# Two sums for the experts' results: even experts scatter into a buffer of their own, merged at the end

## The chip, the cores and the metric

One core of a Trainium2 chip. The metric is the device time of one execution in microseconds (us), lower is better. One execution was also profiled; all rows below come from it.

## The reference

```
x: (4, 512, 512)            # 2048 tokens of 512 channels
r = x; k = v = fside
base = bidirectional_wkv(r, k, v, w, u, cond)      # a forward and a backward scan over the 512 tokens
logits = base @ gate_w.T                           # 32 experts in 8 groups
pick 4 groups, then 4 experts a token; weights = score / sum * 2.5
# each expert takes its first 256 tokens (CAP), the rest are dropped
h = relu(xe @ up_w[e].T)**2                        # 512 -> 256
ye = h @ down_w[e].T                               # 256 -> 512
routed[token] += weight * ye[slot]                 # up to 4 experts add into one token's row
shared = relu(base @ shared_up_w.T)**2 @ shared_down_w.T   # 512 -> 1024 -> 512
return x + routed + shared
```

All values are float32.

## The kernel before

The kernel is written engine by engine; each engine has its own program, and semaphores order them. Products are done in three float32r passes (a high and a low part of each operand), so each piece of weights or activations is first split: ScalarE makes the high part, VectorE the low part.

The work has two stages. In the first (to about 320 us), 16 tiles (4 batches of 512 tokens by 4 blocks of 128 channels) go through the scans, then the router, then the shared expert; its result plus x is written to the rows of `out`. The normalised tokens go to `token_rows` in HBM, 544 floats a row: 512 channels and the 32 weights of the token. VectorE makes two tables of row numbers, `t_gather` and `t_scatter` (128 partitions by 2 columns an expert).

In the second stage the 32 experts go through one after the other, 256 slots (2 halves of 128) each. For expert e: SyncE loads `upT` and `downT` (512 KB each, four buffers deep, `work`); GpSimd gathers the 256 rows with two indirect DMAs into `flat_or_gathered` (four buffers); TensorE transposes them (`turn_expert`, 16 matmuls), multiplies up (24) and down (12); ScalarE scales the result by the slot's weight into `y` (two experts deep; it waits for the scatter of e-2); and GpSimd adds the rows into `out` with two indirect DMAs with `compute_op=add`. Empty slots point at 256 dummy rows behind the 2048 real ones. SyncE zeroes these dummy rows once, from `hq` (`h_square`), which ScalarE overwrites in its first `post`, after a wait for `s_zst`.

As two experts may add into one token's row, scatters run one after the other: `add_result` waits on `s_sc[(u - 1) % 2]` for the scatter of expert e-1. GpSimd's program in the second stage is a hardware loop of four experts a turn, `step(e)`: `gather(e + 3)`, then `add_result(e - 1)`. In a loop the position in the tables is a register, so each index pair is first copied to a fixed place (`copy_index`, to `gather_index` or `scatter_index`, two deep); a gather therefore also waits for the landing of the gather two experts earlier, whose indices lie in the same place. `sdn` (`shared_down`, two buffers of 128 by 8 by 512 floats) holds the shared expert's down weights and isn't used in the second stage.

Of the kernel before, what the change touches and what calls it, by code (L numbers as in the profile page):

```python
# [34 lines left out]
EXP_KLIM = 10686474581524.463  # L35
RAW = 4


def adaln_moe_kernel(nc, xT, kT, xrow, cond, wdec, ubon, gateT, bias, upT, downT, supT, sdownT, out):
    rows = nc.dram_tensor("token_rows", [NTOK, ROW], FP, kind="Internal").ap()  # L40

    ctx = ExitStack()
    with ctx:
# [102 lines left out]
        lsel = oa[:, 0, :, :].rearrange("p g (a b) -> p g a b", a=8)  # L146
        gi = sb("gather_index", [P, 2, NS], I32)
        si = sb("scatter_index", [P, 2, NS], I32)
        wx = sb("slot_weight", [P, RAW, NS])
# [39 lines left out]
        s_sc = [sem("s_scattered0"), sem("s_scattered1")]  # L189
        s_ix = sem("s_index_copied")  # L190

        s_go = sem("s_indirect_may_go")

        NT = B * NC
# [77 lines left out]
        def _(sp):  # L272
# [37 lines left out]
            for s in range(B + 1):  # L310
# [8 lines left out]
                if s == 0:  # L319
                    sp.wait_ge(s_zero, 1)  # L320
                    sp.dma_start(out[NTOK:NTOK + CAP, :].rearrange("(h p) c -> p h c", h=NS),
                                 hq[:, :, :]).then_inc(s_zst, 16)
                if s >= 1:
                    rows_of_x(s - 1)
                    if s == B:
                        results_of(s - 1)
# [9 lines left out]
            with sp.Fori(1, E // RAW) as i:  # L336
                for u in range(RAW):
                    sp.wait_ge(s_upl, i * RAW + (u - RAW + 1))
                    sp.dma_start(raw[:, u, 0:UPW], upT[bass.ds(i * RAW + u, 1)].rearrange("o p n -> (o p) n")).then_inc(s_raw[u], 16)
                    sp.wait_ge(s_dnl, i * RAW + (u - RAW + 1))  # L340
                    sp.dma_start(raw[:, u, UPW:UPW + DNW], downT[bass.ds(i * RAW + u, 1)].rearrange("o p n -> (o p) n")).then_inc(s_raw[u], 16)


# [202 lines left out]
        def _(act):  # L546
# [61 lines left out]
            def post(J):  # L608
# [13 lines left out]
                if J == 0:  # L622
                    act.wait_ge(s_zst, 16)
                act.activation(hq[:, J % 2, :], relu, ACT.Square).then_inc(s_sq, 1)
# [499 lines left out]
        def _(pl):  # L1124
# [44 lines left out]
            pl.sem_inc(s_cst, 1)  # L1169
            base = n[0]  # L1170
            pl.memset(hq[:, :, :], 0.0).then_inc(s_zero, 1)
            for b in range(B):
                store_weights(b)

            def copy_index(dst, src, at, count):
                pl.tensor_copy(dst, src[:, bass.ds(at, NS)]).then_inc(s_ix, 1)  # L1176
                pl.wait_ge(s_ix, count)

            def gather(e, i, u, count):

                if not (isinstance(e, int) and e < RAW):
                    pl.wait_ge(s_tr, 2 * (e - RAW) + 2)
                    pl.wait_ge(s_wx, e - RAW + 1)
                if not (isinstance(e, int) and e < 2):
                    pl.wait_ge(s_xg[(u - 2) % RAW], (i + (u - 2) // RAW + 1) * 32)
                copy_index(gi[:, u % 2, :], tgat, e * NS, count)
                pl.sem_inc(s_go, 1)
                for h in range(NS):
                    pl.indirect_dma_start(xe[:, u, h, :], None, rows[:, :],  # L1189
                                          bass.IndirectOffsetOnAxis(ap=gi[:, u % 2, h:h + 1], axis=0)).then_inc(s_xg[u], 16)  # L1190

            def add_result(e, i, u, count):

                if not (isinstance(e, int) and e < 1):
                    pl.wait_ge(s_sc[(u - 1) % 2], (2 * (i + (u - 1) // PER) + ((u - 1) % PER) // 2 + 1) * 32)
                copy_index(si[:, u % 2, :], tscat, e * NS, count)
                for h in range(NS):
                    pl.wait_ge(s_y, 2 * e + h + 1)
                    pl.sem_inc(s_go, 1)
                    pl.indirect_dma_start(out[:, :], bass.IndirectOffsetOnAxis(ap=si[:, u % 2, h:h + 1], axis=0),  # L1200
                                          yb[:, 2 * (u % 2) + h, :], None, compute_op=ALU.add).then_inc(s_sc[u % 2], 16)

# [5 lines left out]
            for e in range(RAW - 1):  # L1208
                gather(e, 0, e, base + e + 1)
            for i in range(NI):  # L1210
                pl.wait_ge(s_out[i], 16 * B)
            pl.wait_ge(s_zst, 16)


            def step(e, i, u):
                if isinstance(e, int):
                    done = base + RAW - 1 + max(0, min(e, E - 3)) + max(0, e - 1)
                else:
                    done = e * 2 + (base + 2)
                if has(e, 3) and not (isinstance(e, int) and e < 0):  # L1220
                    gather(e + 3, i + (u + 3) // PER, (u + 3) % PER, done + 1)
                    done = done + 1
                if has(e, -1):
                    add_result(e - 1, i + (u - 1) // PER, (u - 1) % PER, done + 1)

            turns(pl, step)
            for x in (0, 1):
                pl.wait_ge(s_sc[x], 32 * E // 2)


# [32 lines left out]
```

## Time and profile before

| | us |
|---|---|
| median of 3 runs | 633.42 |
| lowest and highest | 629.24, 639.29 |
| the profiled execution | 636.36 |
| its span, first to last instruction | 634.6 |

Busy in the span: TensorE 461.1 us (73%), VectorE 418.4 (66%), ScalarE 348.3 (55%), GpSimd 209.0 (33%). The profiled execution lies 2.9 us over the median. Time of an engine is its instructions' own; issuing a DMA isn't counted for SyncE and ScalarE, but GpSimd's making of descriptors is. A share of the DMA of 1.00 means that the packets' times fill all 16 DMA engines.

### The profile page before, as it was taken

The page shows a single profiled execution, that of the slowest core. Times are in us where ns is not written, and L with a number is a line of the kernel's source. Part 1 is how long each engine was busy: PE and PEld are TensorE (multiplying, and loading weights), DVE is VectorE, ACT ScalarE, POOL GpSimd, SP SyncE. Part 2 cuts the span into 40 slices and gives each one's busy share as a digit, 9 for nine tenths or more (in the row PEclk, how much of TensorE's full clock was granted, in tenths as well). Part 3 has the DMA queues.
Part 4 walks back from the last instruction along what each step waited for, and adds up shares of the span by engine and source line. Part 5 has one row for each costly group of instructions (what it writes and reads, how often), then busy time and mean ns, then how long its engine had stood idle before and what let it go on. Part 6 is the DMA issues. An engine that isn't in the chain of part 4 may idle for free.

```text
span 634.6 us, 8023 instructions
## 1 busy us (share of the span) xinstructions
PE 461.1 (73%) x2428; PEld 384.2 (61%) x2428; DVE 418.4 (66%) x763; ACT 348.3 (55%) x520; POOL 209.0 (33%) x223
## 2 busy tenths in 40 slices
PE   0035938877798779899998667877876779669940
PEld 0023725655685557678887666766775768659830
DVE  6999699996999798955387354454644654554600
ACT  5655727735674746344377466464844665566620
POOL 3000000000000000000445476667656766676542
PEclk9997988968799889999999789788977899889975
DMA  8312112322123300074489888899989889987654
GB/s 266 106 63 73 60 54 94 122 98 85 38 99 123 110 5 1 34 279 157 106 292 235 222 189 232 192 246 246 206 209 251 198 219 235 246 205 159 92 65 61
DMA packets 37370, 94.79 MB, mean 149 GB/s; under 512 B 5024, under 2 KB 5152, under 8 KB 37344
## 3 DMA queue, kind: packets, MB, share of 16 engines
q0 software_dynamic: 14464, 34.87, 29.4%
q1 hardware_dynamic: 20288, 55.33, 25.0%
q10 hardware_dynamic: 2592, 4.28, 1.9%
q8 instruction: 12, 0.20, 0.1%
q14 instruction: 14, 0.11, 0.1%
HBM read 68.51 MB, written 25.95 MB: 149 GB/s over the span
## 4 chain that ended last, share of the span: by engine, by line
DVE 28%; DMA 23%; PE 22%; issue 13%; POOL 6%; ACT 5%; SPq 1%; POOLq 1%; DVEq 0%; ACTq 0%
DMA out_rows<-y,scatter_index 15%; PE bank L348 7%; PE bank L349 6%; PE bank L350 6%; DMA flat_or_gathered<-token_rows,gather_index 6%; DVE work L836 5%; DVE work L839 4%; POOL out_rows L1200 4%; DVE work L788 3%; PE bank L466 2%; DVE h_lo L881 2%; DVE work L852 2%; DVE work L843 2%; DMA work<-kT 1%; DVE parts L876 1%
## 5 line engine op out<-in xcount | busy, mean ns | idle before, releaser
L1200 POOL DMA_INDIRECT out_rows<-y,scatter_index x64 | 108.9, 1702 | 39.1 <-ACT y L719 14.8
L1127 POOL DMA_DIRECT2D token_rows<-r_weight x4 | 3.3, 824 | 275.8 <-DVE r_weight L993 275.8
L466 PE MATMUL bank<-ident,flat_or_gathered 128*128 128x128 f32 x256 | 42.7, 321 | 58.3 <-DMA flat_or_gathered<-token_rows,gather_index 57.8
L1189 POOL DMA_INDIRECT flat_or_gathered<-token_rows,gather_index x64 | 68.9, 1076 | 37.0 <-POOL gather_index L1176 26.8
L466 PEld LDWEIGHTS bank<-ident,flat_or_gathered 128*128 128x128 f32 x256 | 35.0, 165 | 67.9 <-issue 63.9
L1080 DVE TENSOR_TENSOR parts<-work,parts 128x1024 fp32r<-128x1024 f32 x32 | 39.4, 1230 | 55.0 <-ACT parts L680 55.0
L348 PE MATMUL bank<-shared_down,h_hi 128*128 128x512 f32 x128 | 53.8, 420 | 23.1 <-DVE h_lo L881 23.1
L719 ACT ACTIVATE y<-bank,slot_weight 128x512 f32<-128x512 f32 x64 | 43.7, 688 | 36.1 <-PE bank L350 19.1
L348 PE MATMUL bank<-parts,shared_up 128*128 128x512 f32 x128 | 55.4, 432 | 10.0 <-ACT h_relu L619 7.5
L349 PE MATMUL bank<-parts,shared_up 128*128 128x512 f32 x128 | 53.6, 419 | 0.0
L350 PE MATMUL bank<-parts,shared_up 128*128 128x512 f32 x128 | 53.4, 417 | 0.0
L348 PE MATMUL bank<-parts,h_hi 128*128 128x512 f32 x128 | 50.8, 397 | 2.5 <-ACT y L719 2.5
L349 PE MATMUL bank<-shared_down,h_hi 128*128 128x512 f32 x128 | 52.3, 408 | 0.0
L350 PE MATMUL bank<-shared_down,h_lo 128*128 128x512 f32 x128 | 52.1, 407 | 0.0
L349 PE MATMUL bank<-parts,h_hi 128*128 128x512 f32 x128 | 50.9, 397 | 0.0
L350 PE MATMUL bank<-parts,h_lo 128*128 128x512 f32 x128 | 50.5, 395 | 0.0
L1092 DVE CAST h_hi<-h_square 128x512 fp32r<-128x512 f32 x32 | 14.8, 464 | 52.9 <-PE bank L350 49.8
L701 ACT ACTIVATE h_relu<-bank 128x512 f32<-128x512 f32 x32 | 19.1, 598 | 53.1 <-PE bank L350 53.1
L348 PE MATMUL bank<-parts,gate_hi 128*32 128x512 f32 x16 | 8.0, 500 | 53.0 <-DVE parts L876 53.0
L348 PEld LDWEIGHTS bank<-shared_down,h_hi 128*128 128x128 f32 x128 | 25.5, 200 | 31.3 <-DVE h_lo L881 26.0
L348 PE MATMUL bank<-shared_up,parts 128*128 128x256 f32 x128 | 41.9, 327 | 0.0
L1085 DVE TENSOR_TENSOR parts<-work,parts 128x1024 fp32r<-128x1024 f32 x32 | 39.0, 1220 | 2.0 <-ACT parts L685 2.0
(174 smaller groups left out, 1328.7 us busy)
## 6 DMA issues: line engine op xcount, KB each, us to landing
work<-upT SPq DMA_DIRECT2D x32, 512.0 KB, 6.5
work<-downT SPq DMA_DIRECT2D x32, 512.0 KB, 5.6
work<-kT SPq DMA_DIRECT2D x16, 256.0 KB, 3.1
work<-xT SPq DMA_DIRECT2D x16, 256.0 KB, 3.8
token_rows<-rows_out ACTq DMA_DIRECT2D x16, 256.0 KB, 2.0
y<-xrow SPq DMA_DIRECT2D x16, 256.0 KB, 4.7
out_rows<-y SPq DMA_DIRECT2D x16, 256.0 KB, 3.5
y<-sdownT SPq DMA_DIRECT2D x4, 512.0 KB, 5.2
```

The costliest lines, as they stand in the source:

```text
L348: pe.matmul(dst, lhs[0], rhs[0], start=first, stop=False)
L349: pe.matmul(dst, lhs[0], rhs[1], start=False, stop=False)
L350: return pe.matmul(dst, lhs[1], rhs[0], start=False, stop=last)
L466: ins = pe.transpose(tbank[n][:, o:o + P], xe[:, u, h, c * P:(c + 1) * P], ident[:, :])
L701: act.activation(hr[:, :], ring[u % 2][:, :], ACT.Relu).then_inc(s_free, 1)
L719: act.activation(yb[:, 2 * (u % 2) + h, :], ybank[h][:, :], ACT.Copy, scale=wx[:, u, h:h + 1]).then_inc(s_y, 1)
L836: return dve.tensor_tensor_scan(dst, decay(n), src, 0.0, ALU.mult, ALU.add)
L839: return link(dve.tensor_tensor_scan(x[:, ::-1], decay(n), x[:, ::-1], 0.0, ALU.mult, ALU.add))
L1080: dve.tensor_tensor(parts[u % 2][:, 1, 0:UPW], raw[:, u, 0:UPW], parts[u % 2][:, 0, 0:UPW].bitcast(FP), ALU.subtract).then_inc(s_upl, 1)
L1085: dve.tensor_tensor(parts[u % 2][:, 1, UPW:UPW + DNW], raw[:, u, UPW:UPW + DNW], parts[u % 2][:, 0, UPW:UPW + DNW].bitcast(FP), ALU.subtra ...
L1189: pl.indirect_dma_start(xe[:, u, h, :], None, rows[:, :], bass.IndirectOffsetOnAxis(ap=gi[:, u % 2, h:h + 1], axis=0)).then_inc(s_xg[u], 16)
L1200: pl.indirect_dma_start(out[:, :], bass.IndirectOffsetOnAxis(ap=si[:, u % 2, h:h + 1], axis=0), yb[:, 2 * (u % 2) + h, :], None, compute_o ...
```

## The change

GpSimd's expert stage is written out for all 32 experts instead of looped. With fixed positions the DMAs read their indices straight from the two tables: `copy_index`, both index buffers and the gather's wait for the gather two experts earlier are gone. The order on the queue stays: gather of e+4, then the scatter of e.

Even experts up to 28 add into `half_sum`, a new tensor in HBM as large as `out`; the odd ones, and 30, add into `out`. A scatter now waits for that of e-2 (same sum); 30 waits for 29, and 31 for 30. `half_sum` is zeroed early by nine further stores of 512 KB (`NZ` = 9) from `hq`, and ScalarE's and GpSimd's waits for `s_zst` cover them all. When expert 28 has landed, SyncE loads the 2048 real rows of `half_sum` (4.2 MB) into `sdn`. When the last scatter has landed, GpSimd adds them into `out` with two direct accumulating DMAs of 2.1 MB.

```diff
@@ -34,10 +34,12 @@
 KLIM = 30.0
 EXP_KLIM = 10686474581524.463
 RAW = 4
+NZ = (NTOK + CAP) // CAP
 
 
 def adaln_moe_kernel(nc, xT, kT, xrow, cond, wdec, ubon, gateT, bias, upT, downT, supT, sdownT, out):
     rows = nc.dram_tensor("token_rows", [NTOK, ROW], FP, kind="Internal").ap()
+    half_sum = nc.dram_tensor("half_sum", [NTOK + CAP, C], FP, kind="Internal").ap()
 
     ctx = ExitStack()
     with ctx:
@@ -144,8 +146,6 @@
         blkbig = nb.rearrange("p (g b e) -> p g b e", g=NG, e=EL)
         dblk = db[:, 2 * NS * E:2 * NS * E + NG * SB].rearrange("p (g b) -> p g b", g=NG)
         lsel = oa[:, 0, :, :].rearrange("p g (a b) -> p g a b", a=8)
-        gi = sb("gather_index", [P, 2, NS], I32)
-        si = sb("scatter_index", [P, 2, NS], I32)
         wx = sb("slot_weight", [P, RAW, NS])
 
 
@@ -187,9 +187,10 @@
         s_esq, s_ehh, s_ehl = sem("s_e_square"), sem("s_e_hi"), sem("s_e_lo")
         s_yd, s_y = sem("s_y_done"), sem("s_y_scaled")
         s_sc = [sem("s_scattered0"), sem("s_scattered1")]
-        s_ix = sem("s_index_copied")
+        s_ix = sem("s_constant_made")
 
         s_go = sem("s_indirect_may_go")
+        s_half, s_whole = sem("s_half_sum_loaded"), sem("s_half_sum_added")
 
         NT = B * NC
         EARLY = len(acc)
@@ -320,6 +321,9 @@
                     sp.wait_ge(s_zero, 1)
                     sp.dma_start(out[NTOK:NTOK + CAP, :].rearrange("(h p) c -> p h c", h=NS),
                                  hq[:, :, :]).then_inc(s_zst, 16)
+                    for q in range(NZ):
+                        sp.dma_start(half_sum[q * CAP:(q + 1) * CAP, :].rearrange("(h p) c -> p h c", h=NS),
+                                     hq[:, :, :]).then_inc(s_zst, 16)
                 if s >= 1:
                     rows_of_x(s - 1)
                     if s == B:
@@ -339,6 +343,11 @@
                     sp.dma_start(raw[:, u, 0:UPW], upT[bass.ds(i * RAW + u, 1)].rearrange("o p n -> (o p) n")).then_inc(s_raw[u], 16)
                     sp.wait_ge(s_dnl, i * RAW + (u - RAW + 1))
                     sp.dma_start(raw[:, u, UPW:UPW + DNW], downT[bass.ds(i * RAW + u, 1)].rearrange("o p n -> (o p) n")).then_inc(s_raw[u], 16)
+
+            sp.wait_ge(s_sc[0], 32 * (E // 2 - 1))
+            for x in (0, 1):
+                sp.dma_start(sdn[x][:, :, :].bitcast(FP),
+                             half_sum[x * NJ * P:(x + 1) * NJ * P, :].rearrange("(p j) c -> p j c", p=P)).then_inc(s_half, 16)
 
 
         @block.tensor
@@ -620,7 +629,7 @@
                     act.wait_ge(s_free, m + 1)
                 wait(act, s_hl, J - 1)
                 if J == 0:
-                    act.wait_ge(s_zst, 16)
+                    act.wait_ge(s_zst, 16 * (1 + NZ))
                 act.activation(hq[:, J % 2, :], relu, ACT.Square).then_inc(s_sq, 1)
                 act.wait_ge(s_sq, J + 1)
                 if J >= 3:
@@ -1167,38 +1176,34 @@
                                  pattern=[[P // NS, NS], [8, 8]], channel_multiplier=-1))
             seq(pl.tensor_tensor(low[:, :], low8[:, 0, :], low8[:, 1, :], ALU.add))
             pl.sem_inc(s_cst, 1)
-            base = n[0]
             pl.memset(hq[:, :, :], 0.0).then_inc(s_zero, 1)
             for b in range(B):
                 store_weights(b)
 
-            def copy_index(dst, src, at, count):
-                pl.tensor_copy(dst, src[:, bass.ds(at, NS)]).then_inc(s_ix, 1)
-                pl.wait_ge(s_ix, count)
-
-            def gather(e, i, u, count):
-
-                if not (isinstance(e, int) and e < RAW):
+            def gather(e):
+
+                i, u = divmod(e, RAW)
+                if e >= RAW:
                     pl.wait_ge(s_tr, 2 * (e - RAW) + 2)
                     pl.wait_ge(s_wx, e - RAW + 1)
-                if not (isinstance(e, int) and e < 2):
-                    pl.wait_ge(s_xg[(u - 2) % RAW], (i + (u - 2) // RAW + 1) * 32)
-                copy_index(gi[:, u % 2, :], tgat, e * NS, count)
                 pl.sem_inc(s_go, 1)
                 for h in range(NS):
                     pl.indirect_dma_start(xe[:, u, h, :], None, rows[:, :],
-                                          bass.IndirectOffsetOnAxis(ap=gi[:, u % 2, h:h + 1], axis=0)).then_inc(s_xg[u], 16)
-
-            def add_result(e, i, u, count):
-
-                if not (isinstance(e, int) and e < 1):
-                    pl.wait_ge(s_sc[(u - 1) % 2], (2 * (i + (u - 1) // PER) + ((u - 1) % PER) // 2 + 1) * 32)
-                copy_index(si[:, u % 2, :], tscat, e * NS, count)
+                                          bass.IndirectOffsetOnAxis(ap=tgat[:, e * NS + h:e * NS + h + 1], axis=0)).then_inc(s_xg[u], 16)
+
+            def add_result(e):
+
+                x = e % 2
+                if e >= E - 2:
+                    pl.wait_ge(s_sc[1 - x], 32 * ((e + 1) // 2))
+                elif e >= 2:
+                    pl.wait_ge(s_sc[x], 32 * (e // 2))
+                dst = half_sum if x == 0 and e < E - 2 else out
                 for h in range(NS):
                     pl.wait_ge(s_y, 2 * e + h + 1)
                     pl.sem_inc(s_go, 1)
-                    pl.indirect_dma_start(out[:, :], bass.IndirectOffsetOnAxis(ap=si[:, u % 2, h:h + 1], axis=0),
-                                          yb[:, 2 * (u % 2) + h, :], None, compute_op=ALU.add).then_inc(s_sc[u % 2], 16)
+                    pl.indirect_dma_start(dst[:, :], bass.IndirectOffsetOnAxis(ap=tscat[:, e * NS + h:e * NS + h + 1], axis=0),
+                                          yb[:, 2 * x + h, :], None, compute_op=ALU.add).then_inc(s_sc[x], 16)
 
             pl.wait_ge(s_tab, 1)
             pl.wait_ge(s_flo, NT)
@@ -1206,26 +1211,25 @@
             for x in (0, 1):
                 pl.wait_ge(s_rowd[x], 16 * NI * B // 2)
             for e in range(RAW - 1):
-                gather(e, 0, e, base + e + 1)
+                gather(e)
             for i in range(NI):
                 pl.wait_ge(s_out[i], 16 * B)
-            pl.wait_ge(s_zst, 16)
-
-
-            def step(e, i, u):
-                if isinstance(e, int):
-                    done = base + RAW - 1 + max(0, min(e, E - 3)) + max(0, e - 1)
-                else:
-                    done = e * 2 + (base + 2)
-                if has(e, 3) and not (isinstance(e, int) and e < 0):
-                    gather(e + 3, i + (u + 3) // PER, (u + 3) % PER, done + 1)
-                    done = done + 1
-                if has(e, -1):
-                    add_result(e - 1, i + (u - 1) // PER, (u - 1) % PER, done + 1)
-
-            turns(pl, step)
+            pl.wait_ge(s_zst, 16 * (1 + NZ))
+
+
+            gather(RAW - 1)
+            for e in range(E):
+                if e + RAW < E:
+                    gather(e + RAW)
+                add_result(e)
             for x in (0, 1):
                 pl.wait_ge(s_sc[x], 32 * E // 2)
+            pl.wait_ge(s_half, 32)
+            for x in (0, 1):
+                pl.dma_start(out[x * NJ * P:(x + 1) * NJ * P, :].rearrange("(p j) c -> p j c", p=P),
+                             sdn[x][:, :, :].bitcast(FP), accum_op=ALU.add,
+                             max_dma_last_dim=8192).then_inc(s_whole, 16)
+            pl.wait_ge(s_whole, 32)
 
 
 def kernel(**inputs):
```

## Rows read from the trace of the kernel before

**Rows 1.** The page's 40 slices of the span, busy tenths of each.

```profile
PE   0035938877798779899998667877876779669940
POOL 3000000000000000000445476667656766676542
DMA  8312112322123300074489888899989889987654
```

**Rows 2.** The list of waits, whole span: total us, times, longest us.

```profile
PE bank L466 <- DMA flat_or_gathered<-token_rows,gather_index: 57.8, 18, 6.1
...
POOL scatter_index L1176 <- DMA out_rows<-y,scatter_index: 39.7, 21, 3.7
```

**Rows 3.** GpSimd's timeline: one turn, without a wait for a scatter.

```profile
556.62 1.63 POOL L1200 DMA_INDIRECT out_rows<-y,scatter_index  x1 [0.93 <-POOL scatter_index L1176]
558.54 1.60 POOL L1200 DMA_INDIRECT out_rows<-y,scatter_index  x1 [0.30 <-issue]
559.56 0.78 POOL L1176 COPY gather_index<-t_gather 128x2 int32 x1
561.18 1.23 POOL L1189 DMA_INDIRECT flat_or_gathered<-token_rows,gather_index  x1 [0.84 <-POOL gather_index L1176]
562.72 0.98 POOL L1189 DMA_INDIRECT flat_or_gathered<-token_rows,gather_index  x1 [0.30 <-issue]
...
564.80 1.67 POOL L1200 DMA_INDIRECT out_rows<-y,scatter_index  x1 [0.92 <-ACT y L719]
```

**Rows 4.** GpSimd's timeline: scatters of experts 0, 28, 30 and 31.

```profile
330.90 1.62 POOL L1200 DMA_INDIRECT out_rows<-y,scatter_index  x1 [1.45 <-ACT y L719]
...
599.49 1.58 POOL L1200 DMA_INDIRECT out_rows<-y,scatter_index  x1 [0.82 <-ACT y L719]
...
615.84 1.56 POOL L1200 DMA_INDIRECT out_rows<-y,scatter_index  x1 [0.82 <-ACT y L719]
...
622.65 0.18 POOL L1176 COPY scatter_index<-t_scatter 128x2 int32<-128x2 int32 x1 [3.39 <-DMA out_rows<-y,scatter_index]
623.66 1.56 POOL L1200 DMA_INDIRECT out_rows<-y,scatter_index  x1 [0.82 <-POOL scatter_index L1176]
```

**Rows 5.** Windows of two turns each, then of 240 us: busy us (count), clock, DMA, GB/s.

```profile
330.90:350.18 19.28, 17.37 (x117) 15.47 (x117) 13.09 (x19) 14.48 (x22) 11.79 (x11) 1.00 0.96 249
...
446.58:465.86 19.28, 13.19 (x85) 11.84 (x83) 11.84 (x17) 12.63 (x19) 13.74 (x12) 0.88 0.95 234
...
581.54:600.82 19.28, 17.93 (x119) 16.06 (x118) 12.84 (x20) 14.65 (x23) 11.55 (x11) 1.00 0.61 100
...
340.00:580.00 240.00, 183.74 (x1087) 165.73 (x1086) 119.92 (x174) 136.99 (x197) 155.63 (x149) 0.87 0.90 221
```

**Rows 6.** Windows of plain transfers, gathers, one scatter; GB/s of 617 to 624 in 40 slices.

```profile
276.00:288.00 12.00, 12.00 (x68) 9.77 (x67) 10.18 (x50) 5.59 (x9) 0.75 (x1) 1.00 1.01 367
305.00:316.00 11.00, 11.00 (x54) 9.22 (x53) 2.61 (x4) 3.44 (x7) 5.63 (x7) 1.00 0.61 152
618.00:622.00 4.00, 0.00 (x0) 0.00 (x0) 0.00 (x0) 0.00 (x0) 1.26 (x1) 0.50 0.96 124
...
GB/s 0 0 0 0 0 117 70 94 117 94 117 129 176 222 164 117 129 94 82 70 82 140 105 94 211 211 129 140 82 12 0 0 0 0 0 0 0 0 0 0
```

**Rows 7.** Early: SyncE's zero store and the next load, its landing, ScalarE's first square.

```profile
50.66 0.43 SPq L321 DMA_DIRECT2D out_rows<-h_square  x1
56.40 0.34 SPq L277 DMA_DIRECT2D work<-kT  x1
...
out_rows<-h_square SPq DMA_DIRECT2D x1, 512.0 KB, 4.3
...
70.47 0.62 ACT L624 ACTIVATE h_square<-onehot_a 128x512 f32<-128x512 f32 x1
```

**Rows 8.** Issue to landing of all scatters (median us); one landing on the chain.

```profile
out_rows<-y,scatter_index POOLq DMA_INDIRECT x64, 5.0
...
617.70 4.89 DMA out_rows<-y,scatter_index
```

## The prediction

> **What bounds the kernel now.** I read the page first, for the shape of the run [rows 1]. The first 45% or so is VectorE's stage, with little DMA; from about 320 us on, in the expert stage, the DMA row stands at 7 to 9 tenths, and in the last two slices TensorE is idle while GpSimd and the DMA still work. So there are three stretches to price: the early stage, the steady expert loop, and the tail.
>
> In the steady loop the list of waits names a ring. TensorE stands 57.8 us for gathered rows, the transposes of line 466 [rows 2]. That is no slow gather: the gather is issued late, because GpSimd stands in its program at the copy of a scatter index until the scatter of the expert before has landed, 39.7 us in 21 waits, up to 3.7 us each [rows 2]. The code makes this wait: all scatters add into the same rows of `out`, so expert e may start only when expert e-1 has landed. GpSimd's own timeline shows a turn without such a wait [rows 3]: from scatter start to scatter start 8.2 us where nothing waits (556.62 to 564.80): 1.92 to the second scatter's start, 1.02 to the index copy, 1.62 for this copy and its semaphore (559.56 to 561.18), 2.52 for two gathers (to 563.70), and 1.10 for the second copy with its semaphore. The first scatter starts at 330.90, that of expert 28 at 599.49 [rows 4]: 28 turns in 268.6 us, 9.59 us a turn. In the tail the serial chain is bare: the scatters of 28, 30 and 31 start at 599.49, 615.84 and 623.66, each expert waiting for the one before, about 8.0 us apart; from a start to the next index copy, that is to the landing, are 6.8 us (615.84 to 622.65), so the last lands at about 630.5 [rows 4].
>
> **What the change gives in the loop.** It takes out the two index copies with their semaphores (1.62 and 1.10 us an expert), the gather's wait for the landing of two experts earlier, and, as even experts go to `half_sum` and odd ones to `out`, it lets a scatter wait for e-2 and not e-1. GpSimd's own turn falls from 8.2 to about 5.5 to 6 us (8.2 less 2.7). A chain of one parity needs 6.8 us of scatter and landing, 0.7 of ScalarE's result (its buffer also waits for e-2, as before) and up to 0.3 of issue: under 9 us for two experts, so it bounds nothing above 5 us a turn. The order of gathers and scatters on GpSimd's queue is the old one: gather e+4, then scatter e. What is late next is one of two things.
>
> TensorE: in the window from 581.54 it is busy 17.93 of 19.28 us at the full granted clock, with 119 matmuls [rows 5]. One expert is 52 (16 transposes, 24 up, 12 down), so that is 7.8 us an expert. This is the floor at full clock.
>
> The DMA engines: from 340 to 580 us their mean share is 0.90 at 221 GB/s [rows 5]. 0.90 of a turn of 9.59 is 8.6 us of full DMA an expert. Priced singly: weights 1.05 MB at 367 GB/s for share 1.01, 2.9 us; three experts' gathers in the window from 305 take 0.61 of 11 us, 2.2 each; 0.52 MB of accumulating scatter at 124 GB/s for share 0.96, 4.1 us [rows 6]. They sum to 9.2, and the mixture does with 8.6, as packets of different queues overlap a little. Two windows of two turns each, with shares of 0.96 and 0.95, moved 249 and 234 GB/s [rows 5]; an expert's 2.13 MB (1.05 weights, 0.56 gathered, 0.52 scattered) at 249 is 8.6 us, at 234 is 9.1. Nothing of this DMA work is removed. So the pace lies between 7.8 (TensorE alone, if part of the share is only waiting for a late gather) and 9.4 (share 0.92 of the present packets: nearly nothing gained). I take 8.7, by the full-share row: 28 turns are 243.6 us, a gain of 25.0; bounds 50 and 5.
>
> **What it costs early.** Ten stores of 512 KB instead of one go out from 50.66 us on SyncE's queue [rows 7]; ten at about 0.45 us each are issued by 55.2, before the next load there (56.40, which waited for VectorE). One landed in 4.3 us [rows 7]; 4.7 MB more at the 363 GB/s of plain transfers is 13.0 us, so all have landed by 50.7 + 4.3 + 13.0 = 68.0. The first reader of the wait is ScalarE's square into `hq` at 70.47, 2.5 us later [rows 7]; the loads behind them (from 56.40 on) are of tiles that are worked on later, three ahead. I cost it at nothing; the cover is those 2.5 us, and at half the rate (180 GB/s) 10 us would show. Bound 0 to 10.
>
> **Tail.** Unlike its neighbours, expert 30 goes to `out`, behind 29, and 31 behind 30. So of the three serial steps left after expert 28 only the one from 28 to 29 is freed, and then TensorE sets it: 8.0 us. The next two are 6.8 and 0.3 for the release (instead of the 1.0 us with the copy): 7.1 each, and 6.8 for the last landing: 29.0, where before 31.0 stood (599.49 to 630.5). SyncE's load of the 4.2 MB of `half_sum` is released when expert 28 has landed, and shares the DMA engines with the scatters of 29, 30 and 31: 11.6 us of full DMA in a stretch of 22 us whose scatters want 12. It is in time, and stretches them a little: the median landing of all 64 scatters, most of them with loads of weights beside them, is 5.0 us, and that of a bare one in the tail 4.89 [rows 8]. I take 3 us, bounds 0 and 11.6. Tail: +1.0 net.
>
> **Merge.** After the last landing nothing hides it: two accumulating DMAs of 2.1 MB. Issue on GpSimd about 1.5 us (1.56 us for a scatter of 128 descriptors [rows 4]; here 256 each, the second beside the first's data). The data, 4.19 MB: no direct accumulate is in this trace. Nearest is the scatter, 129 GB/s at full share (124/0.96), 32.5 us; but each of its stretches is short, with a start and an end: within them the finest slices reach 176 to 222 GB/s [rows 6], 18.9 us at the top. A long direct DMA with pieces of 8 KB instead of 2 KB should sit nearer to the slices: I take 170, 24.7 us. Landing behind the last data about 2.5 us (4.89 us of the scatter's landing [rows 8] less some 2.2 of its data). Together 28.7; bounds 23 and 37.
>
> The Trainium skill, "DMA: Bandwidth & Descriptors", section "Anatomy of one DMA — SWDGE (gpsimd) path", fits a GpSimd DMA as about 2.0 us plus its bytes at 436 GB/s. By it the merge's data would take 9.6 us, and the sum would be 15 us lower; the scatter's 124 GB/s at a share of 0.96 speaks against it here.
>
> **Sum**, against the profiled execution (636.36 us; its span 634.6, so 1.8 us lie around it): 636.4 - 25.0 + 0 + 1.0 + 28.7 = 641.1 us. The profiled execution lies 2.9 above the median of the runs, 633.42, so I forecast 638 us.
>
> **Rivals.** (A) The DMA engines are full already, and waits of one scatter for another were only where the queue showed: with two scatters in flight every packet takes longer. For it: shares of 0.95 and 0.96 in windows whose turns took about 9.6 us [rows 5], and the scatter's 4.1 us of DMA an expert, the dearest item, is untouched. Against: the mean share is 0.90, and TensorE's 57.8 us of waits are long single ones. The pace is then 9.3 us, the gain 8, and the time 636.4 - 8 + 1 + 28.7 - 2.9 = 655. This is the case of the other sign; my forecast is itself close to zero, and it decides from a pace of 8.53 us (28 times 1.06 us pay for 29.7): above that the change loses. (B) Much of the DMA share is waiting, and the loop falls to TensorE's work with a clock that stays up: 7.9 us a turn, gain 47.3, time 616. For it: packets of two queues are counted beside each other (shares of 1.01), and the granted clock in the window from 581.54 is 1.00 without idle stretches. Against: of the two busy windows neither moved over 249 GB/s, and 7.9 needs 270. (C) The merge runs at the plain rate of 363 GB/s, as a direct DMA with large pieces: 1.5 + 11.6 + 2.5 = 15.6 us instead of 28.7, time 625. Against: every accumulate in the trace, taken over its stretch, runs at a third of the plain rate. (The fit of the Trainium skill, "DMA: Bandwidth & Descriptors", quoted at the merge, belongs to this case.) That the change doesn't do what it says (scatters stay serial because ScalarE's `y` buffer waits) I give nothing: that wait is for e-2 too.
>
> **Chances.** Forecast 0.42, A 0.33, B 0.15, C 0.10. Alone, the forecast's range is 626 to 651 (pace 8.4 to 9.0, merge 25 to 33). For 8 in 10 I reach to B's nearer half and past A: 616 to 662. About 2% is what a measurement of this kernel can tell, that is below 620.7 and above 646.1: faster 0.18 (nearly all of B, a little of C), slower 0.34 (most of A, the top of the forecast), within 0.48.
>
> **What would show it.** In the loop: no index copies; GpSimd waiting for ScalarE's `y`, not for scatters; scatter starts 8.7 us apart; the DMA share 0.97 or more; TensorE's 57.8 us of waits for gathers down to a few. The stores have landed by 68 us and ScalarE's first square doesn't wait for them. At the end two direct DMAs of GpSimd, 25 to 30 us with all engines idle, at 130 to 220 GB/s. The forecast is wrong if the pace is under 8.4 or over 9.0, or the merge under 23 or over 37 us.

## The result and the profile after

| | before | after |
|---|---|---|
| median, us | 636.36 (4 runs) | 603.94 (4 runs) |
| lowest and highest | 629.24, 640.73 | 602.60, 609.59 |
| the profiled execution, its span | 636.36, 634.6 | 609.59, 607.9 |

The ratio after to before is 0.958, with a 95% interval of 0.9485 to 0.9675. The forecast was 638 us with a range of 616 to 662, so the change is faster and the time lies below the range.

The page of the kernel after, in 40 slices of 15.2 us:

```profile
PE   0034946857797769989999959999979899896000
POOL 4000000000000000000036578888878878782410
DMA  7316611423103500019249999999999999978586
```

Beside [rows 1], the expert stage has become denser: GpSimd stands at 7 and 8 tenths where it had 4 to 7, TensorE at 9, the DMA at 9 throughout. TensorE is without work in the last three slices, where before it was so in the last one only.

The list of waits (total us, times, longest us), to compare with [rows 2]:

```profile
PE bank L475 <- DMA flat_or_gathered<-token_rows,t_gather: 21.6, 15, 7.1
...
ACT y L728 <- DMA out_rows<-y,t_scatter: 18.0, 5, 10.1
...
POOL out_rows L1205 <- ACT y L728: 17.1, 7, 12.8
POOL flat_or_gathered L1191 <- issue: 16.8, 55, 0.3
...
POOL half_sum L1205 <- issue: 14.8, 25, 2.9
POOL out_rows L1205 <- issue: 13.8, 22, 6.0
```

TensorE's wait for gathered rows fell from 57.8 to 21.6 us, and GpSimd's 39.7 us for earlier scatters are gone from the loop. Nearly every DMA of GpSimd there has 0.3 us of "issue" ahead of it. Seven scatters have more: 6.0, 2.9, 0.7, 2.2, 1.6, 2.1 and 1.2 us, 0.5 us a turn beyond the usual 0.3. The program waits there for `y` and for the scatter of e-2; which of the two it was, the view doesn't show. One of ScalarE's waits for a scatter is 10.1 us long, and one of GpSimd's for `y` 12.8; both belong to the tail.

GpSimd's timeline, one turn of the loop (compare [rows 3]):

```profile
408.87 1.61 POOL L1205 DMA_INDIRECT half_sum<-y,t_scatter  x1 [0.30 <-PE bank L475]
410.79 2.00 POOL L1205 DMA_INDIRECT half_sum<-y,t_scatter  x1 [0.30 <-issue]
413.10 1.01 POOL L1191 DMA_INDIRECT flat_or_gathered<-token_rows,t_gather  x1 [0.30 <-issue]
414.41 1.02 POOL L1191 DMA_INDIRECT flat_or_gathered<-token_rows,t_gather  x1 [0.30 <-issue]
415.74 1.62 POOL L1205 DMA_INDIRECT out_rows<-y,t_scatter  x1 [0.30 <-ACT y L728]
```

From scatter start to scatter start it is 6.87 us (408.87 to 415.74), with no pause over 0.3 us: GpSimd makes one DMA's descriptors after the other. The first scatters of experts 0 and 28 to 31, then the merge (compare [rows 4]):

```profile
329.10 1.62 POOL L1205 DMA_INDIRECT half_sum<-y,t_scatter  x1 [0.80 <-ACT y L728]
...
542.67 1.56 POOL L1205 DMA_INDIRECT half_sum<-y,t_scatter  x1 [1.20 <-issue]
...
549.19 1.56 POOL L1205 DMA_INDIRECT out_rows<-y,t_scatter  x1 [2.37 <-ACT y L728]
...
566.09 1.56 POOL L1205 DMA_INDIRECT out_rows<-y,t_scatter  x1 [12.78 <-ACT y L728]
...
573.57 1.56 POOL L1205 DMA_INDIRECT out_rows<-y,t_scatter  x1 [4.07 <-DMA out_rows<-y,t_scatter]
...
581.02 2.55 POOL L1229 DMA_DIRECT2D out_rows<-shared_down  x2 [4.03 <-issue]
```

| stretch, us | before | after | difference | forecast |
|---|---|---|---|---|
| span's start to the first scatter | 330.9 | 329.1 | -1.8 | 0 |
| first scatter to that of expert 28 (28 turns) | 268.6 | 213.6 | -55.0 | -25.0 |
| a turn | 9.59 | 7.63 | | 8.7 |
| expert 28's scatter to the last landing | 31.0 | 38.3 | +7.3 | +1.0 |
| last landing to the span's end | 4.1 | 26.9 | +22.8 | +28.7 |

The sum of the differences is -26.7, as the spans say. Nearly all of the miss is the loop.

Windows of the kernel after, its loop and then its merge (span of the window, busy us and count of TensorE, its weight loads, VectorE, ScalarE and GpSimd, then granted clock, DMA share, GB/s):

```profile
340.00:540.00 200.00, 178.80 (x1145) 160.44 (x1144) 123.33 (x183) 142.47 (x209) 158.20 (x106) 0.96 1.01 270
...
585.00:600.00 15.00, 0.00 (x0) 0.00 (x0) 0.00 (x0) 0.00 (x0) 0.00 (x0) 0.50 1.02 213
```

In the loop the DMA moved 270 GB/s at a share of 1.01, where before it moved 221 at 0.90 [rows 5]. GpSimd's 106 DMAs took 158.20 us, 6.0 us for the four of a turn; with four pauses of 0.3 that is 7.2 of the 7.63 us.

### The profile page after: what moved, and what is told of

The parts are those of the page before. It is cut to its first block and busy times, and to the rows that moved or that the text cites. A ratio compares the mean times of both kernels' runs of the same rounds, so it can differ in the third digit from the quotient of the medians.

```text
span 607.9 us, 7750 instructions
## 1 busy us (share of the span) xinstructions
PE 444.6 (73%) x2428; PEld 368.3 (61%) x2428; DVE 414.8 (68%) x763; ACT 346.4 (57%) x520; POOL 202.3 (33%) x161
## 5 line engine op out<-in xcount | busy, mean ns | idle before, releaser
L1191 POOL DMA_INDIRECT flat_or_gathered<-token_rows,t_gather x64 | 70.2, 1097 | 46.8 <-issue 16.8
L1205 POOL DMA_INDIRECT out_rows<-y,t_scatter x34 | 64.1, 1884 | 36.1 <-ACT y L728 17.1
L357 PE MATMUL bank<-shared_down,h_hi 128*128 128x512 f32 x128 | 53.2, 415 | 22.4 <-DVE h_lo L890 22.4
L1205 POOL DMA_INDIRECT half_sum<-y,t_scatter x30 | 56.0, 1868 | 16.8 <-issue 14.8
L475 PE MATMUL bank<-ident,flat_or_gathered 128*128 128x128 f32 x256 | 36.5, 288 | 22.1 <-DMA flat_or_gathered<-token_rows,t_gather 21.6
L358 PE MATMUL bank<-shared_down,h_hi 128*128 128x512 f32 x128 | 51.5, 402 | 0.0
L475 PEld LDWEIGHTS bank<-ident,flat_or_gathered 128*128 128x128 f32 x256 | 30.3, 148 | 31.0 <-issue 28.5
L357 PE MATMUL bank<-shared_up,parts 128*128 128x256 f32 x128 | 39.3, 307 | 0.0
L890 DVE TENSOR_TENSOR h_lo<-h_square,h_hi 128x512 fp32r<-128x512 f32 x32 | 21.8, 684 | 25.2 <-ACT h_hi L641 25.0
```

What stands on the lines that cost most here:

```text
L357: pe.matmul(dst, lhs[0], rhs[0], start=first, stop=False)
L358: pe.matmul(dst, lhs[0], rhs[1], start=False, stop=False)
L475: ins = pe.transpose(tbank[n][:, o:o + P], xe[:, u, h, c * P:(c + 1) * P], ident[:, :])
L890: dve.tensor_tensor(hl[:, J % 3, :], hq[:, J % 2, :], hh[:, J % 3, :].bitcast(FP), ALU.subtract).then_inc(s_hl, 1)
L1191: pl.indirect_dma_start(xe[:, u, h, :], None, rows[:, :], bass.IndirectOffsetOnAxis(ap=tgat[:, e * NS + h:e * NS + h + 1], axis=0)).then_i ...
L1205: pl.indirect_dma_start(dst[:, :], bass.IndirectOffsetOnAxis(ap=tscat[:, e * NS + h:e * NS + h + 1], axis=0), yb[:, 2 * x + h, :], None, c ...
```

## The experiments

The pace is always (start of expert 28's scatter less that of expert 0) / 28. The loop of the changed kernel stands unchanged in six other runs (without merge, late load, and the variants of the end); their paces are 7.25, 7.29, 7.34, 7.35, 7.37 and 7.48 with 7.63 for the changed kernel's own profile: their spread is 0.38 us a turn, or 11 us of span, so a smaller difference between two single profiles shows nothing by itself.

### One half of the change, then the other

`one_sum`: written out, indices read from the tables, one sum.

```diff
-                if e >= E - 2:
+                if e >= 1:
                     pl.wait_ge(s_sc[1 - x], 32 * ((e + 1) // 2))
-                elif e >= 2:
-                    pl.wait_ge(s_sc[x], 32 * (e // 2))
-                dst = half_sum if x == 0 and e < E - 2 else out
+                dst = out
```
(and no zeroing, load or merge of `half_sum`)

> Written out with indices from the tables, but one sum: each scatter waits for the one before, no half_sum, no stores, load or merge for it. Theory S (the serial wait for expert e-1 held the loop at 9.59 us): the pace stays at 9.0 us or more and the time at 620 or above. Theory C (the index copies and their semaphores, 2.7 us of each of GpSimd's turns, made the wait bind): a serial turn is 6.8 us from scatter start to landing, some more under load, and 0.3, so 7.5 to 8.3 us; the span ends at 575 to 600, and this half of the change beats the whole of it.

`two_sums_copies`: the changed kernel with the copies and the gather's wait put back.

```diff
+                if e >= 2:
+                    pl.wait_ge(s_xg[(u - 2) % RAW], ((e - 2) // RAW + 1) * 32)
+                copy_index(gi[:, u % 2, :], tgat, e * NS)
...
+                copy_index(si[:, x, :], tscat, e * NS)
```

> Written out, two sums as in the changed kernel, but with the index copies and the gather's wait back. Theory S: the pace stays near the changed kernel's 7.6 us (GpSimd's turn of 8.2 us with copies would allow 8.2 at the best, so 8.2), span about 625. Theory C: the copies alone cost 1 us a turn or more, pace 8.6 to 9.2, span 635 or more.

| pace, us a turn | one sum | two sums |
|---|---|---|
| index copies | 9.59 (before) | 8.63 (`two_sums_copies`) |
| no copies | 9.21 (`one_sum`) | 7.63 (after) |

`one_sum` took 623.83 us, ratio 0.981 (0.973 to 0.989) over three rounds: faster, but by just under 2%. `two_sums_copies`, a single execution, has a span of 636.6. The first run is as theory S had it (9.0 or more), the second as theory C had it (8.6 to 9.2): neither theory holds alone. Taking the copies out of the serial chain wins 0.38 us a turn, the second sum alone 0.96, both 1.96 (2.2 with 7.35, the median of the seven equal loops). The 0.38 is no more than the spread of single profiles, but the timed ratio has it too (12 us over 28 turns are 0.4). They help each other, as each lifts another bound.

Two things are not separated by the table. The kernel before is a hardware loop and the other three are written out; and "index copies" takes in the gather's wait for the gather two experts earlier, though GpSimd never stood at it: the copies of gather indices have 0.0 us of idle time ahead of them in both kernels of that row. And with the pace TensorE's granted clock rose, from 0.87 in the kernel before to 0.91 (`one_sum`), 0.92 (`two_sums_copies`) and 0.96 (after), all from 340 to 540 us. An expert's 44 matmuls took 7.5 us of TensorE before and 6.9 after, so part of the gain may have come by way of the clock; no run holds it fixed.

GpSimd's own rows in `one_sum`, one turn and the next scatter:

```profile
407.00 2.01 POOL L1194 DMA_INDIRECT out_rows<-y,t_scatter  x1 [3.36 <-DMA out_rows<-y,t_scatter]
409.31 1.58 POOL L1194 DMA_INDIRECT out_rows<-y,t_scatter  x1 [0.30 <-issue]
411.20 1.39 POOL L1182 DMA_INDIRECT flat_or_gathered<-token_rows,t_gather  x1 [0.30 <-issue]
412.89 0.98 POOL L1182 DMA_INDIRECT flat_or_gathered<-token_rows,t_gather  x1 [0.30 <-issue]
417.14 1.62 POOL L1194 DMA_INDIRECT out_rows<-y,t_scatter  x1 [3.27 <-ACT y L719]
```

One scatter waits 3.36 us for the landing of the one before, the next 3.27 us for `y`: the ring is still closed, and from 330 to 540 us TensorE still waits 40.6 us for gathered rows. With two sums and the copies it is open (from 330 to 572 us the copies of scatter indices wait 0.2 us in all), but GpSimd's own turn with copies (8.2 us in [rows 3]) stands in the way: 8.63. The second sum alone would have paid nothing here: 28 turns of 0.96 us are 27, about what its merge and its longer tail cost.

### What bounds the new pace

Three things were relieved one by one in the changed kernel: the DMA engines (half of the weights left out), GpSimd (every other gather left out from expert 4 on), and TensorE (one pass of three left out).

```diff
-                    sp.dma_start(raw[:, u, 0:UPW], upT[bass.ds(i * RAW + u, 1)].rearrange("o p n -> (o p) n"))
+                    sp.dma_start(raw[:, u, 0:UPW // 2], upT[bass.ds(i * RAW + u, 1)].rearrange("o p n -> (o p) n")[:, 0:UPW // 2])
```
(and so for `downT` and the first four experts)

> The changed kernel, but only half of each expert's up and down weights is loaded (stale values stand for the rest): 0.52 MB less of DMA an expert, by the trace 1.45 us of full DMA of 7.8; GpSimd's, TensorE's, ScalarE's and VectorE's work stays. Theory D (the DMA engines bound the new pace of 7.3 to 7.6 us): the pace falls to what binds next, 6.7 to 6.8. Theory G (GpSimd's making of descriptors, back to back at 6.8 us a turn where nothing stretches it, bounds it): the pace stays at 6.9 to 7.3.

```diff
-                for h in range(NS):
+                for h in range(NS if e < RAW else 1):
                     pl.indirect_dma_start(xe[:, u, h, :], None, rows[:, :],
```
(the waits for the gathers count one instead of two)

> The changed kernel with the second half of each gather left out from expert 4 on (stale rows stand for it): GpSimd has 1.3 us less a turn, the DMA engines about 1 us less, TensorE the same. Theory G: the pace falls from 7.3 to 7.6 to what binds next, TensorE's 6.7 us, so 6.7 to 6.9. Theory D: also lower, by the DMA's 1 us at most; with the run of half weights, which takes more from the DMA and nothing from GpSimd, the two are told apart: G says this run gains more, D says that one does.

```diff
-                        ins = three(ybank[h][:, :], [x[:, u % 2, hb * CAP + h * P:hb * CAP + (h + 1) * P] for x in (hh, hl)],
+                        ins = pair(ybank[h][:, :], [x[:, u % 2, hb * CAP + h * P:hb * CAP + (h + 1) * P] for x in (hh, hl)],
```
(`pair` is `three` without its last matmul; so for `expert_up`)

> The changed kernel with two instead of three passes in the experts' products (the low part of the first operand is left out): TensorE has about 1.9 us less an expert. If TensorE shared in the bound the pace falls below 7.2; by theories G and D it stays at 7.3 to 7.6.

The paces are 7.08 us with half the weights, 6.58 with one gather, 7.18 with two passes. Windows of the three, in this order (columns as above):

```profile
350.00:500.00 150.00, 140.66 (x924) 126.74 (x924) 99.29 (x147) 115.13 (x169) 122.69 (x86) 0.98 1.01 225
```

```profile
350.00:500.00 150.00, 149.46 (x1009) 136.04 (x1008) 108.53 (x161) 125.55 (x184) 113.87 (x69) 1.00 1.06 283
```

```profile
350.00:500.00 150.00, 109.84 (x671) 97.18 (x672) 99.09 (x145) 112.84 (x168) 121.53 (x86) 0.92 1.05 296
```

Half the weights takes 0.52 MB an expert from the DMA, one gather 0.28 MB; yet the second gains 0.8 us a turn against the median loop of 7.35, the first 0.3, because the second takes 1.3 us from GpSimd. This is what theory G said and theory D did not. There TensorE is busy 149.46 of 150 us at the full clock with 1009 matmuls, 6.5 us for the 44 of an expert, and that is the next bound.

GpSimd's own instructions say the same. Four DMAs at their mean, with four pauses of 0.3 us, are 7.2 us in the changed kernel (pace 7.63), 6.9 with half the weights (7.08) and 6.9 with two passes (7.18); the three that one gather leaves, with three pauses, are 5.9 (6.58), so there GpSimd has time over. Theory G holds: GpSimd's making of descriptors is the first bound of the changed kernel, 6.8 to 6.9 us where nothing is stretched. The mean turn is longer for two reasons: some scatters' rows take 2.0 to 2.5 us instead of 1.6, and a few scatters start late (0.5 us a turn in the changed kernel's profile, 0.2 with half the weights). What stretches the rows was not separated; as half the weights gave 0.3 us, the load on the DMA engines may have a part in it. TensorE is close behind: a quarter less of its work gave 0.2 us, which is within the spread. And the DMA share is 1.01 with 225 GB/s, 1.06 with 283 and 1.05 with 296: the share doesn't say how much the engines can still take.

These are single profiles, and the changed kernel wasn't run beside them; the kernel before was, and took 647.84 us, where its median beside the changed kernel was 636.36. So the order of the three stands, and their gains against 7.35 are rough.

The same relief of the DMA in the kernel before:

> The kernel before with half of each expert's weights left out (stale values stand for the rest). The forecast's step said that the DMA engines carry 8.6 us of work an expert and would bound the loop once the wait is gone. If the old pace of 9.59 us came from the serial ring alone, it only follows the shorter landing of the scatters: 9.0 to 9.4. If DMA work set it, it falls by the 1.45 us of the loads, to 8.1 to 8.3, where GpSimd's own turn of 8.2 stops it.

Its pace is 9.08, inside the 9.0 to 9.4 of a ring and far from the 8.1 to 8.3 of a bound by DMA work. So DMA work alone did not set the old pace either. How much it had a part is open: against 9.59 the gain is 0.5 us a turn, a third of the 1.45 priced, but the kernel before, run beside this one, took 26.0 us longer than it (647.84 against 621.82), and that would be 0.9 us a turn if all of it lay in the loop. Nor is the shorter landing shown: from 350 to 500 us the scatters' median is 5.3 us before and 5.2 here, the gathers' 6.1 and 5.2.

### The load beside the scatters, and the merge

`no_merge` leaves out load and merge; `load_late` waits with the load for the last landing.

```diff
-            sp.wait_ge(s_sc[0], 32 * (E // 2 - 1))
+            for x in (0, 1):
+                sp.wait_ge(s_sc[x], 32 * E // 2)
```

> The changed kernel without the load of half_sum and without the merge (the even experts' results are left out of the output). By the timeline of the changed kernel the merge is 22.8 us net of the 4.1 us that follow the last landing anyway, and the load holds up expert 29's scatter. If the load is what stretches the tail, expert 29's scatter lands 7 us after its start and not 16, and the span is 607.9 - 22.8 - 8 = 577; if it isn't, the span is 585.

> The changed kernel with the load of half_sum released only when the last scatter has landed. The scatters of 29 to 31 are undisturbed (landing 7 us after start, 8 to 9 us won), and 4.2 MB of load lie bare, 11.6 us by the plain rate and 2 for the start: span 607.9 - 8.5 + 13 = 612. If the load disturbed nothing it would be 620.

`no_merge` has a span of 566.8, `load_late` of 604.6, 10 and 7 us under what was expected, because their loops ran at 7.29 and 7.35 us a turn (28 times 0.3 are 8 to 9). In both, expert 30's scatter follows that of 29 by 8.1 to 8.3 us and not 16.9: the load is what stretched it. Three of the four other variants came out under their expectations too, which reckon from 607.9, the span with the slowest of the seven equal loops; so the first two columns of the table decide. The variants of the end, from the start of expert 28's scatter to the issue of the merge, and from there to the span's end:

| | 28 to merge | merge to end | span |
|---|---|---|---|
| after | 38.3 | 26.9 | 607.9 |
| `load_late` | 41.8 | 26.8 | 604.6 |
| `alt_end`: 30 in the even sum, load behind it | 35.8 | 26.8 | 596.6 |
| `merge_2k`: pieces of 2 KB | 38.6 | 27.1 | 601.2 |
| `merge_direct`: `half_sum` read straight from HBM | 30.2 | 26.7 | 589.7 |
| `merge_direct_end`: that, and 30 in the even sum | 24.0 | 26.7 | 589.4 |

```diff
-            pl.wait_ge(s_half, 32)
             for x in (0, 1):
                 pl.dma_start(out[x * NJ * P:(x + 1) * NJ * P, :].rearrange("(p j) c -> p j c", p=P),
-                             sdn[x][:, :, :].bitcast(FP), accum_op=ALU.add,
+                             half_sum[x * NJ * P:(x + 1) * NJ * P, :].rearrange("(p j) c -> p j c", p=P), accum_op=ALU.add,
                              max_dma_last_dim=8192).then_inc(s_whole, 16)
```
(`merge_direct`; SyncE's load goes too. `merge_2k` has 2048 in the last line instead.)

```diff
-                if e >= E - 2:
-                    pl.wait_ge(s_sc[1 - x], 32 * ((e + 1) // 2))
-                elif e >= 2:
+                if e >= 2:
                     pl.wait_ge(s_sc[x], 32 * (e // 2))
-                dst = half_sum if x == 0 and e < E - 2 else out
+                dst = half_sum if x == 0 else out
```
(in `merge_direct_end` and `alt_end`; in the latter the load waits for `s_sc[0]` at 32 * (E // 2))

> Only the merge straight from HBM; expert 30 goes to out as in the changed kernel. Span 599 if the rate holds (8 to 9 us won in the tail); the difference to the run with both shows what expert 30's own sum is worth, expected 5 us.

> Two changes at the end of the changed kernel: the merge reads half_sum straight from HBM (no load into SBUF, so nothing stands beside expert 29's scatter), and expert 30 stays with the even sum, so that 30 waits for 28 and 31 for 29. If the load is what stretched the tail: from the start of expert 28's scatter to the last landing 30 us without the load, less about 5 for the freed step of 30 and 31, so 25 instead of 38; if the accumulate from HBM runs at the 202 GB/s of the packets from SBUF, 23 us of merge as before: span 595 or less, ratio to the kernel before about 0.935. If reading both sides from HBM halves the rate, 20 us more: 615.

> Expert 30 stays with the even sum, and the load into SBUF starts when it has landed. The scatters are undisturbed but for expert 31's; 11 us of load lie half bare. Span about 600 to 603, between the changed kernel and the merge straight from HBM.

> The changed kernel with the merge's pieces cut to 2 KB instead of 8 KB. The forecast held larger pieces for quicker (170 GB/s against the scatter's 129). The trace of the changed kernel gives 649 ns for a piece of 8 KB; if pieces of 2 KB take the scatter's usual 178 ns, 4.2 MB take 22.8 us against 20.8, and GpSimd has four times the descriptors to make, which may show as some us: span 2 to 8 us more than 608. If the rate fell to the scatter's 129 GB/s it would be 12 us more.

The merge itself costs the same in all: 26.7 to 27.1 us to the end, of which 4.1 stood there before. Windows of 15 us within the merge, of `merge_direct` and of `merge_2k`:

```profile
567.00:582.00 15.00, 0.00 (x0) 0.00 (x0) 0.00 (x0) 0.00 (x0) 0.00 (x0) 0.50 1.05 217
```

```profile
578.00:593.00 15.00, 0.00 (x0) 0.00 (x0) 0.00 (x0) 0.00 (x0) 0.00 (x0) 0.50 1.13 204
```

217 GB/s with both sides in HBM, 213 from SBUF in the changed kernel, 204 in pieces of 2 KB. Without the load the tail is 8.1 us shorter (38.3 to 30.2), and keeping expert 30 in the even sum gives 6.2 more (24.0). The last rows of GpSimd in `merge_direct_end`:

```profile
538.73 1.56 POOL L1198 DMA_INDIRECT half_sum<-y,t_scatter  x1 [1.20 <-issue]
...
545.25 1.56 POOL L1198 DMA_INDIRECT out_rows<-y,t_scatter  x1 [2.36 <-ACT y L723]
...
550.85 1.56 POOL L1198 DMA_INDIRECT half_sum<-y,t_scatter  x1 [1.48 <-issue]
...
554.58 1.56 POOL L1198 DMA_INDIRECT out_rows<-y,t_scatter  x1 [0.30 <-issue]
...
562.70 1.94 POOL L1221 DMA_DIRECT2D out_rows<-half_sum  x2 [4.69 <-DMA out_rows<-y,t_scatter]
```

Single spans of `merge_direct` and `merge_direct_end` don't show these 6.2 us, since their equal loops ran at 7.25 and 7.48 us a turn, 6.4 us apart the other way. `merge_direct_end` was timed in three rounds: 589.21 us median, ratio to the kernel before 0.920 (0.910 to 0.929). The changed kernel, in other rounds, has 0.958 (0.9485 to 0.9675), so it beats both kernels.

## Why the prediction missed

- **What bounds the kernel now: right in the main.** The serial wait closed the ring: TensorE's wait for gathers fell from 57.8 to 21.6 us (not to "a few"), and `one_sum`, which keeps the wait, keeps a pace of 9.21. But lifting the wait alone is worth only 0.96 us a turn; the rest needs the copies gone too.
- **The pace of the loop: wrong, and it is the step that failed.** It said 8.7 us, "by the full-share row", since "nothing of this DMA work is removed". It took a share times a time for work that has to be done. The runs show that the packets' time isn't fixed. From 340 to 540 us, before and after:

```profile
q0 software_dynamic: 9198, 22.32, 58.0%
q1 hardware_dynamic: 6047, 22.04, 31.2%
```

```profile
q0 software_dynamic: 11727, 28.31, 64.5%
q1 hardware_dynamic: 7070, 25.73, 36.0%
```

  GpSimd's queue filled 58.0% of 200 us for 22.32 MB, 5.2 us a MB, and afterwards 64.5% for 28.31, 4.6 us a MB; the other queue's price stayed (2.8). With half the weights, from 350 to 500 us, the prices are 5.0 and 3.5:

```profile
q0 software_dynamic: 9463, 22.84, 75.4%
q1 hardware_dynamic: 5973, 10.88, 25.2%
```

  Moreover the shares of the two add up past 1: the relieved kernels moved 283 and 296 GB/s at 1.05. So the forecast's ceiling of 249 GB/s was no ceiling. Nor did its window hold two turns: the scatters start at 330.90, 343.83 and 354.87, so it held one and a half.
- **TensorE's floor: wrong by a count.** I took 52 matmuls an expert, with 16 transposes. The kernel has 8 (4 channel blocks by 2 halves; line 466 counts 256 over 32 experts), so an expert is 44, and the same row gives 17.93 / (119 / 44) = 6.6 us, not 7.8. `one_gather` shows 6.58 with TensorE hardly ever idle. (The 16 in the description of the kernel ahead of the prediction are the same slip.) Rival B had the right direction and the nearest time, 616. Its first half held, that much of the share is waiting; its bound did not: it named TensorE, and the loop stops at GpSimd. That its 7.9 came near the measured pace was luck, as the floor under it was miscounted.
- **GpSimd's turn: wrong, and never weighed as a bound.** It said 5.5 to 6 us, 8.2 less the 2.7 of the copies. It is 6.87. In [rows 3] the copy starts 1.02 us after a scatter whose row lasts 1.60, so the copy lay partly beside the descriptors; and two pauses of 0.3 us come in its place. Adding the four DMA rows of [rows 3] (1.63, 1.60, 1.23, 0.98 and four times 0.3) would have given 6.6, level with TensorE's 6.6 when that is counted rightly.
- **Early stage: right in the sum, not in the issue.** ScalarE's first square starts at 69.85 without a wait. The nine stores cost SyncE 1.2 us each instead of 0.45, so that the next load went out at 61.8 instead of 56.4; no engine shows a wait for it:

```profile
50.45 0.43 SPq L322 DMA_DIRECT2D out_rows<-h_square  x1
50.93 10.83 SPq L325 DMA_DIRECT2D half_sum<-h_square  x9
61.81 1.27 SPq L278 DMA_DIRECT2D work<-kT  x1
```

- **Tail: mis-sized.** 8.0, 7.1 and 7.1 us were right for an undisturbed tail (6.5, 8.3 and 7.9 in `merge_direct`), but the load beside it cost 8 us and not 3: expert 29's scatter was held up while the load took the engines (379 GB/s from 552 to 563 us at a share of 1.01). I had judged it by loads of 0.5 MB; this one is 4.2 MB at once.

```profile
552.00:563.00 11.00, 5.42 (x24) 3.95 (x22) 1.12 (x2) 2.47 (x4) 1.31 (x1) 0.98 1.01 379
```

- **Merge: right in kind, 6 us too dear.** 28.7 against 22.8. The data took some 20 us (213 GB/s, not 170): issued at 581.02, it ended before 603.0. The landing behind it was priced at 2.5 us, but only 4.9 us are left to the span's end, 4.1 of which the kernel before has behind its last landing too: less than 1 us. Rival C's plain rate (363) isn't reached: an accumulate runs at 0.6 of it. By the fit of the Trainium skill, "DMA: Bandwidth & Descriptors", section "Anatomy of one DMA — SWDGE (gpsimd) path", an estimate for the data of these bytes is 9.6 us: this trace doesn't agree with it for accumulating DMAs, at about 20 us.

```profile
602.00:603.00 1.00, 0.00 (x0) 0.00 (x0) 0.00 (x0) 0.00 (x0) 0.00 (x0) 0.50 0.79 164
603.00:607.90 4.90, 0.00 (x0) 0.00 (x0) 0.00 (x0) 0.00 (x0) 0.00 (x0) 0.50 0.00 0
```

With the measured pace in the forecast's sum (-55.0 instead of -25.0) it would have been 608 us, 4 us off the median: tail and merge nearly cancel.

## What to carry to other kernels

A DMA share near 0.9 under a serial wait is no ceiling: before using it as a floor of the next pace, add up every engine's own rows for one turn, that of the descriptor-making engine included, and count instructions from a row, not from memory. Two edits that lift two bounds of one ring can be worth more together (1.96 us a turn) than the sum of each alone (0.38 and 0.96), so test them in a table of two by two. Don't put a large load beside short scatters on whose landing a chain waits.

## What the runs showed of the hardware

An accumulating DMA reads its source from HBM as fast as from SBUF (217 and 213 GB/s), in pieces of 8 KB or 2 KB nearly alike (213 and 204). The time of a queue's packets is no fixed price: GpSimd's queue took 5.2 us a MB in the kernel before, 4.6 in the changed one and 5.0 with half the weights; what moves it was not separated. A DMA share above 1 doesn't tell the rate: 225, 283 and 296 GB/s all went with 1.01 to 1.06. Making the descriptors of an indirect DMA of 128 rows kept GpSimd busy in the changed kernel for 1.1 us (gather) and 1.9 us (accumulating scatter) on average, with 0.3 us between two, and that bounded its loop.
